# Node stage of a graph-network kernel: one more pipeline stage at each end, layer 2 in blocks of 128 and 44 features

**Trace summary.** The page is one execution under the profiler, slowest core; times in us unless marked ns, Lnnn a source line. Parts: engine busy times, 40 slices in busy tenths (PEclk is TensorE's granted clock), DMA queues, the critical chain, the costliest instruction groups (busy, mean ns, idle before and its releaser), DMA issues.

```text
span 526.1 us, 16623 instructions
## 1 busy us (share of the span) xinstructions
PE 482.1 (92%) x5386; PEld 359.9 (68%) x5386; DVE 432.4 (82%) x1123; ACT 342.3 (65%) x636; POOL 312.4 (59%) x612
## 2 busy tenths in 40 slices
PE   0399999999999999999999999997799999999982
PEld 0288888888888888888888888885655555565441
DVE  4579999999999999999999999998657677667652
ACT  0277767676767676767676767674377777777752
POOL 5748585858585858585858585555254454554531
PEclk9999999999999999999999999999599999999997
DMA  3632613131313131313131316210000000100001
GB/s 102 214 73 71 198 36 116 34 116 34 116 34 116 34 116 34 116 34 116 34 116 34 116 34 181 85 33 1 1 6 21 22 20 22 40 22 21 20 21 39
DMA packets 41083, 34.11 MB, mean 65 GB/s; under 512 B 3647, under 2 KB 39291, under 8 KB 41059
## 3 DMA queue, kind: packets, MB, share of 16 engines
q1 hardware_dynamic: 40203, 33.56, 21.1%
q10 hardware_dynamic: 856, 0.27, 0.2%
HBM read 19.11 MB, written 14.71 MB: 64 GB/s over the span
## 4 chain that ended last, share of the span: by engine, by line
PE 73%; DVE 9%; ACT 6%; POOL 5%; issue 3%; DMA 3%; SPq 0%; DVEq 0%; POOLq 0%
PE ps L898 38%; PE ps L918 11%; PE ps L903 7%; PE ps L1011 5%; PE ps L930 5%; PE ps L889 4%; PE ps L999 3%; POOL yrstd L612 3%; ACT o_sb L494 2%; DVE u L686 2%; ACT nrm L472 2%; DVE ybn L822 2%; ACT z L465 2%; DVE bn L779 1%; DVE y L816 1%
## 5 line engine op out<-in xcount | busy, mean ns | idle before, releaser
L898 PE MATMUL ps<-w2t,h 128*128 128x128 f32 x1664 | 212.9, 282 | 0.2
L898 PEld LDWEIGHTS ps<-w2t,h 128*128 128x128 f32 x1664 | 195.4, 193 | 2.5 <-issue 1.2
L416 ACT ACTIVATE relu<-ps 128x512 f32<-128x512 f32 x208 | 112.9, 595 | 104.8 <-PE ps L903 104.8
L689 DVE SCALAR_TENSOR_TENSOR h<-ps,relu 128x512 f32<-128x512 f32 x208 | 134.0, 686 | 25.3 <-ACT relu L416 23.7
L412 ACT ACTIVATE h<-ps 128x1024 f32<-128x1024 f32 x104 | 106.0, 1019 | 2.7 <-PE ps L889 2.7
L569 POOL TENSOR_TENSOR d_part<-d_sb,zero_pc 128x128 bf16<-128x128 f32 x104 | 45.1, 434 | 92.0 <-ACT d_sb L426 88.9
L918 PE MATMUL ps<-h,onehot 128*32 128x129 f32 x1664 | 67.5, 279 | 2.4 <-DVE accT L723 2.3
L700 DVE TENSOR_TENSOR onehot<-iota,dst_rel 128x256 f32<-128x256 f32 x104 | 66.2, 637 | 1.1 <-issue 1.0
L711 DVE TENSOR_SCALAR cq<-iota,node_q,d_sb 128x49 bf16<-128x49 f32 x104 | 59.1, 568 | 0.9 <-ACT d_sb L426 0.9
L918 PEld LDWEIGHTS ps<-h,onehot 128*32 128x32 f32 x1664 | 39.6, 109 | 29.5 <-issue 29.5
L686 DVE SCALAR_TENSOR_TENSOR u<-z 107x512 f32<-107x512 f32 (+3 forms) x52 | 35.3, 696 | 24.3 <-ACT z L465 22.9
(11 more groups left out here) (84 smaller groups left out, 607.0 us busy)
## 6 DMA issues: line engine op xcount, KB each, us to landing
parts_dram<-ea_part SPq DMA_DIRECT2D x39, 288.0 KB, 2.7
a<-parts_dram SPq DMA_DIRECT2D x104, 108.0 KB
out<-o_sb SPq DMA_DIRECT2D x11, 256.0 KB, 2.2
ea_sb<-in_ea SPq DMA_DIRECT2D x13, 192.0 KB, 3.2
gdst<-in_dst_g SPq DMA_DIRECT2D x1, 416.0 KB
dst_sb<-in_dst_t SPq DMA_DIRECT2D x1, 416.0 KB, 5.2
wu<-in_wu1t SPq DMA_DIRECT2D x1, 214.0 KB
base_b<-base_dram SPq DMA_DIRECT2D x1, 208.0 KB, 3.0
```

The costliest lines, as they stand in the source:

```text
L416: act.activation(relu2[:, j % 2, g, :], ps[:, z2_bank(j, g), :], ACT.Relu, scale=1.0 - SLOPE)\
L689: return dve.scalar_tensor_tensor(out=out_, in0=z, scalar=SLOPE, in1=relu, op0=ALU.mult, op1=ALU.add)
L898: pe.matmul(ps[:, z2_bank(j, g), t * P:(t + 1) * P], h1[:, j % 2, g, t * P:(t + 1) * P], w2t[:, :], start=t == 0, stop=False, skip_group_c ...
```

**Starting point.**

| quantity | value |
|---|---|
| time, median of 3 runs | 528.73 us (528.43 to 530.5) |
| time of the profiled execution | 527.9 us |
| its span | 526.1 us |
| PE (TensorE matmul) busy | 482.1 us, 92% |
| DVE (VectorE) busy | 432.4 us, 82% |
| ACT (ScalarE) busy | 342.3 us, 65% |
| POOL (GpSimd) busy | 312.4 us, 59% |

**Reference program.**

```python
h = leaky(edge_attr @ Wm1.T + bm1)            # 106250 edges, 5 -> 128
h = leaky(h @ Wm2.T + bm2)                    # 128 -> 128
msg = h @ Wm3.T + bm3
aggr = segment_sum(msg, dst, 6250)
cat = concatenate([x, aggr], -1)              # 6250 nodes, 256
nrm = layernorm(cat) * ln_g + ln_b
u = leaky(nrm @ Wu1.T + bu1)                  # 256 -> 214
u = leaky(u @ Wu2.T + bu2)                    # 214 -> 172
y = u @ Wu3.T + bu3                           # 172 -> 128
out = layernorm(x + y)                        # no gain, no bias
```

**Patch.** Only the node stage and the tiles that it uses are changed. The steps run from -3 to SUPERS+2 instead of -3 to SUPERS. In step s TensorE runs layer 1 of group s, layer 3 of s-2, the transposes of s+1, layer 2 of s-1 and the message product of s+3. Layer 2's 172 outputs become one block of 128 features and one of 44, padded with zero weights to 64. The small block is computed for the two halves of a group's nodes separately: the first half in output partitions 0 to 63, the second in 64 to 127, each 256 nodes wide. Layer 3 contracts the 128 features for each of four node tiles and then adds the small block, with weights held in both partition halves; its output covers half of each of two PSUM banks, the small block's sums the first half of one of them. `u1` is double-buffered. VectorE no longer normalises part of group 1. GpSimd sets three pads to zero and SyncE issues four more small loads, both early in the edge loop or before it.

```diff
         lng = sb("lng", [P, 2])
         lnb = sb("lnb", [P, 2])
         wu1 = sb("wu1", [P, 2, U1])
-        wu2 = sb("wu2", [H1, 2, U2])
-        wu3 = sb("wu3", [H2, 2, D])
+        wu2 = sb("wu2", [H1, 2, P + HALF])
+        wu3 = sb("wu3", [P, 2, D])
         bu1c = sb("bu1c", [H1, 2])
-        bu2c = sb("bu2c", [H2, 2])
+        bu2c = sb("bu2c", [P, 2])
         bu3b = sb("bu3b", [P, D])
...
         mrs = sb("mrs", [P, 2, ST])
         nrm = sb("nrm", [P, 2, ST, 2 * D])
         nrmT = sb("nrmT", [P, 2, ST * P])
-        z1, u1 = (sb(n, [H1, 2, ST * P]) for n in ("z1", "u1"))
-        z2, u2 = (sb(n, [H2, 2, ST * P]) for n in ("z2", "u2"))
+        z1 = sb("z1", [H1, 2, ST * P])
+        u1 = sb("u1", [H1, 2, 2, ST * P])
+
+        z2a, u2a = (sb(n, [P, ST * P]) for n in ("z2a", "u2a"))
+        z2b, u2b = (sb(n, [P, ST * HALF]) for n in ("z2b", "u2b"))
         y = sb("y", [P, 2, ST, D])
         ybn = sb("ybn", [P, ST, 6])
...
             for j in range(LAG):
                 step(TURNS + j, j, lambda n, j=j: n > j)
 
-        def node_steps(step, first, last):
-            for s in range(first, last + 1):
-                step(s, s % 2, lambda q, s=s: 0 <= s + q < SUPERS)
+        def node_steps(step):
+
+            for s in range(-3, SUPERS + 3):
+                step(s, lambda q, s=s: 0 <= s + q < SUPERS)
 
         def tiles_of(n):
             return FIRST if n == 0 else ST
 
+        def tail_of(n):
+
+            return (HALF, P) if n == 0 else (P, 2 * P)
+
         def from_tile(n):
             return 0 if n == 0 else n * ST + (FIRST - ST)
+
+
+        layer3 = ps[:, 6:8, :].rearrange("p b n -> p (b n)")[:, 2 * P:6 * P]
 
         block = ctx.enter_context(nc.Block())
 
...
                     act.activation(nrmT[:, h, 0:n], ps[:, 1 + h, 0:n], ACT.Identity,
                                    bias=lnb[:, h:h + 1], scale=lng[:, h:h + 1]).then_inc(nrmT_ready, 1)
 
-            def add_bias(s, done, read, z, bank, bias, rows, ready):
+            def add_bias1(s):
                 n = tiles_of(s) * P
                 for h in range(2):
-                    act.wait_ge(done, 2 * s + h + 1)
+                    act.wait_ge(u1_done, 2 * s + h + 1)
                     if s >= 1:
-                        act.wait_ge(read, 2 * s + h - 1)
-                    act.activation(z[:, h, 0:n], ps[0:rows, bank + h, 0:n], ACT.Identity, bias=bias[:, h:h + 1])\
-                        .then_inc(ready, 1)
+                        act.wait_ge(u1_ready, 2 * s + h - 1)
+                    act.activation(z1[:, h, 0:n], ps[0:H1, 3 + h, 0:n], ACT.Identity, bias=bu1c[:, h:h + 1])\
+                        .then_inc(z1_ready, 1)
+
+            def add_bias2(s):
+                n = tiles_of(s) * P
+                rows, m = tail_of(s)
+                act.wait_ge(u2_done, 2 * s + 1)
+                if s >= 1:
+                    act.wait_ge(u2_ready, 2 * s - 1)
+                act.activation(z2a[:, 0:n], ps[:, 5, 0:n], ACT.Identity, bias=bu2c[:, 0:1]).then_inc(z2_ready, 1)
+                act.wait_ge(u2_done, 2 * s + 2)
+                if s >= 1:
+                    act.wait_ge(u2_ready, 2 * s)
+                act.activation(z2b[0:rows, 0:m], ps[0:rows, 6, 0:m], ACT.Identity, bias=bu2c[0:rows, 1:2])\
+                    .then_inc(z2_ready, 1)
 
             def normalise(n, first):
                 nt, t0, b = tiles_of(n), from_tile(n), n % 2
...
-                    last = scaled(msg[:, b, t, :], t, 1)
-                if not first:
-                    last.then_inc(nrm_ready, 1)
+                    for t in range(nt):
+                        last = scaled(x_sb[:, t0 + t, :], t, 0)
+                else:
+                    for t in range(nt):
+                        last = scaled(msg[:, b, t, :], t, 1)
+                last.then_inc(nrm_ready, 1)
 
             def finish(n):
                 nt, b = tiles_of(n), n % 2
@@ -500,24 +528,21 @@
                     act.dma_start(out[t0 * P:(t0 + nt // 2) * P, :].rearrange("(t p) f -> p t f", p=P),
                                   o_sb[:, b, 0:nt // 2, :]).then_inc(out_stored[b], 16)
 
-            def act_step(s, par, has):
-                if has(0):
-                    scale_nrmT(s)
-                if has(1):
-                    normalise(s + 1, True)
-                if has(0):
-                    add_bias(s, u1_done, u1_ready, z1, 3, bu1c, H1, z1_ready)
-                hurry = s == SUPERS - 1
-                if has(-1) and not hurry:
-                    finish(s - 1)
+            def act_step(s, has):
+                if has(-3):
+                    finish(s - 3)
                 if has(1):
                     normalise(s + 1, False)
                 if has(0):
-                    add_bias(s, u2_done, u2_ready, z2, 5, bu2c, H2, z2_ready)
-                if hurry:
-                    finish(s - 1)
-
-            node_steps(act_step, -2, SUPERS)
+                    add_bias1(s)
+                if has(2):
+                    normalise(s + 2, True)
+                if has(1):
+                    scale_nrmT(s + 1)
+                if has(-1):
+                    add_bias2(s - 1)
+
+            node_steps(act_step)
 
         @block.gpsimd
         def _(pool):
...
                 pool.wait_ge(step, 3 * n + 3)
                 pool.tensor_tensor(m[:, b, 0:nt], m[:, b, 0:nt], r[:, b, 0:nt], ALU.mult).then_inc(done, 1)
 
-            def pool_step(s, par, has):
-                if has(-1):
-                    scales(s - 1, ystats_ready, yrstd_step, out_ready, 1, ymv, yrstd, ymrs, yrstd_ready)
+            def pool_step(s, has):
                 if has(2):
                     scales(s + 2, stats_ready, rstd_step, nrm_ready, 2, mv, rstd, mrs, rstd_ready)
-                if has(0):
-                    add_bu3(s, par)
-
-            node_steps(pool_step, -2, SUPERS)
+                if has(-1):
+                    add_bu3(s - 1)
+                if has(-2):
+                    scales(s - 2, ystats_ready, yrstd_step, out_ready, 1, ymv, yrstd, ymrs, yrstd_ready)
+
+            node_steps(pool_step)
 
         @block.vector
         def _(dve):
...
                     last = dve.bn_aggr(mv[:, t, :], bn[:, t, :])
                 last.then_inc(stats_ready, 1)
 
-            def mlp_leaky(s, z_ready, read, read_per, u, z, ready):
+            def leaky1(s):
                 n = tiles_of(s) * P
+                if s >= 2:
+                    dve.wait_ge(u2_done, 2 * (s - 1))
                 for h in range(2):
-                    if h == 0 and s >= 1:
-                        dve.wait_ge(read, read_per * s)
-                    dve.wait_ge(z_ready, 2 * s + h + 1)
-                    leaky(u[:, h, 0:n], z[:, h, 0:n]).then_inc(ready, 1)
+                    dve.wait_ge(z1_ready, 2 * s + h + 1)
+                    leaky(u1[:, s % 2, h, 0:n], z1[:, h, 0:n]).then_inc(u1_ready, 1)
+
+            def leaky2(s):
+                n = tiles_of(s) * P
+                rows, m = tail_of(s)
+                if s >= 1:
+                    dve.wait_ge(u3_done, s)
+                dve.wait_ge(z2_ready, 2 * s + 1)
+                leaky(u2a[:, 0:n], z2a[:, 0:n]).then_inc(u2_ready, 1)
+                dve.wait_ge(z2_ready, 2 * s + 2)
+                leaky(u2b[0:rows, 0:m], z2b[0:rows, 0:m]).then_inc(u2_ready, 1)
 
             def residual(n):
                 nt, b = tiles_of(n), n % 2
...
                 dve.wait_ge(xb_ready, n + 1)
                 if n >= 2:
                     dve.wait_ge(out_ready, n - 1)
-                dve.tensor_tensor(y[:, b, 0:nt, :], ps[:, 7, 0:nt * P].rearrange("p (t f) -> p t f", f=D),
+                dve.tensor_tensor(y[:, b, 0:nt, :], layer3[:, 0:nt * P].rearrange("p (t f) -> p t f", f=D),
...
                     last = dve.bn_aggr(ymv[:, t, :], ybn[:, t, :])
                 last.then_inc(ystats_ready, 1)
 
-            def normalise_first():
-                dve.wait_ge(rstd_ready, 2)
-                dve.wait_ge(t_done, 2)
-                for t in range(ST):
-                    last = dve.tensor_scalar(nrm[:, 1, t, 0:D], x_sb[:, from_tile(1) + t, :], rstd[:, 1, t:t + 1],
-                                             mrs[:, 1, t:t + 1], ALU.mult, ALU.add)
-                last.then_inc(nrm_ready, 1)
-
             def finish_second_half(b):
                 dve.wait_ge(yrstd_ready, SUPERS)
                 dve.wait_ge(out_stored[b], 16 * ((SUPERS - 1) // 2))
@@ -843,30 +873,25 @@
                                              ymrs[:, b, t:t + 1], ALU.mult, ALU.add)
                 last.then_inc(second_half, 1)
 
-            def dve_step(s, par, has):
-                if has(-1):
-                    residual(s - 1)
-                    dve.wait_ge(ybn_ready, s)
-                if has(2) and s != -2:
-                    x_stats(s + 2)
-                if has(-1):
-                    y_moments(s - 1)
-                if s == SUPERS:
-                    finish_second_half(1 - par)
-                if s == 0:
```

(130 more changed lines are left out.)

**Estimate beforehand.** TensorE's matmuls, about 11 us, bound the old step; a loop of about 9.8 us the new, taken as 10.05. Ten intervals save 12 us, draining costs about 4, net about 9: 519.5 us, range 514.5 to 525.5.

**Effect.** New time over old: 0.972, so faster.

The changed kernel takes 514.37 us (median of 4, 514.09 to 514.59) against 528.85 us before: ratio 0.972, 95% interval 0.9706 to 0.9733. The profiled execution took 514.09 us with a span of 512.2 us, 13.9 us less than before.

A forecast was written before the change was run, and what follows sets the result against it.

The forecast's parts named there:

- less work in layers 2 and 3, by overlapping halves: Node stage on TensorE: two overlapping strips save 0.9 us in layer 2, paired row halves about 0.5 us in layer 3.
- the strongest way to slower: The 44-feature halves don't overlap: step stays at 11.2 us, two extra pipeline stages add 3 us, 532 us; slower 0.04.
- TensorE's work a step: Steady node-stage step: about 11 us of matmuls set it before; about 9.7 us after, and the wait goes.
- the next loop: Node stage, y through scaling, normalising, layer 1's bias and leaky, less statistics: about 9.8 us, becoming the limit.
- 10.05 us for all ten intervals: Node-stage steps: each taken as 10.05 us after the change, ten such intervals saving 12 us.
- Filling: Start of the node-stage pipeline: costs little, since layers 2 and 3 are only postponed.
- Draining: End of the node-stage pipeline: postponed work of layers 2 and 3 comes back, about 4 us later.
- From that y to the end: After the last group's y: the 8.5 us to the end stay.

**Why the prediction had the direction and fell 5 us short.**

**The main cause.** The gain comes from two parts, and the second needs the first. In the kernel before, the chain that ended last runs from y through VectorE, GpSimd and ScalarE and through TensorE only in layer 3 (start us, us, what):

```profile
462.36 0.70 DVE y L816
...
465.76 1.55 POOL yrstd L612
...
468.02 1.25 ACT o_sb L494 x3
...
470.03 0.58 ACT z L465
...
471.55 2.04 PE ps L1011 x16
473.61 0.70 DVE y L816
```

From y to y this is the 11.25 us of the old step. The new program order takes this loop off the critical path: alone it brings the step to 10.42 us, all of it TensorE's work, and the kernel from 528.7 to 523.7 us. The blocks of 128 and 44 with overlapping halves then bring the step to 9.82 us, still TensorE's work, and the kernel to 514.4 us. With the old order the same blocks give nothing, 528.9 us: the loop still takes 10.82 us, and what that gains is for the most part lost again in filling the pipeline (2.3 of 3.1 us in the profiled execution).

**Right: less work in layers 2 and 3, by overlapping halves.** The forecast was 0.9 and 0.5 us a step. End to end on TensorE's chain, layer 2 went from 3.44 us (the new order with the old blocks) to 2.73 us and layer 3 from 1.79 to 1.54. With all nodes in one strip and one row half the step was 11.10 us and the kernel took 531.0 us, so overlap is what makes the blocks pay; the forecast named just this as the strongest way to slower, with 532 us. The Trainium skill, TensorEngine Tiling (Array Packing), section Tiling Modes, says that different tiles of the array can load weights and multiply in parallel; the trace agrees, with 1.01 us for two strips of 256 nodes against 1.86 us for one of 512.

**Right in the sum, wrong in its parts: TensorE's work a step.** It was forecast as 9.7 us and is 9.82. Two errors nearly cancel. The forecast had about 11 us of matmuls set the old step, read from a step of 11.25 us that showed one wait of 0.37 us, with the loop close behind; it was the loop that set it. The same matmuls without waits take 10.42 us, so 0.83 us of the old step was slack. And the blocks save 0.95 us in layers 2 and 3, not 1.4, of which their neighbours give back 0.34: the transposes behind layer 3's row halves went from 0.88 to 1.02 us and the message product behind layer 2's strips from 0.89 to 1.09, with shapes unchanged. The same page's Tiling Modes section says that changing the tiling mode drains TensorE; that fits these two rows, which come right behind such a change. With a single strip and a single row half they took the same 1.09 and 1.02 us, and in the kernel that leaves out layer 3's 64-row matmuls the transposes took 0.90 us, so it is the narrow neighbours and not their overlap; no run here shows a drain by itself.

**Wrong limit, with a number that fitted by luck: the next loop.** The loop from y over the scaling, the normalising of messages and layer 1 was summed to 9.8 us and named as the new limit. The new limit is TensorE's own work, 9.82 us: the trace has no wait on TensorE in the steady part. Leaving out half of layer 2's strips and layer 3's share of the 44 features, about 1.15 us (half of 1.01, and 0.65), brought the step to 9.28 us and no further, and the chain then ran through the message statistics, not through y. So the loops lie about 0.54 us below TensorE's work, and the one that was summed is not the first.

**The step that failed: 10.05 us for all ten intervals.** The sum put 0.25 us on top of its own 9.8 without a term that it stands for, and used the steady value for steps that are not steady. Measured, the ten intervals from layer 1 of group 2 to layer 1 of the last are 95.4 us, not 100.5: seven at 9.82, the first at 9.13, when the groups behind are still small, and the last two at 8.73 and 8.90, when no message product is left. Those three give 3.4 of the missing 5.1 us, and the seven steady ones 1.6. Before the change the same ten intervals took 112.0 us and not ten times 11.25, so they save 16.6 us where the forecast had 12.

**The rest was small.** Filling was expected to cost little and gained 2.3 us, since layer 1 no longer waits for layers 2 and 3 of the group before. Draining was put at 4 us and cost 5.1 us, from layer 1 of the last group to its y. From that y to the end it was 8.43 us, against a forecast of 8.5. These three together cost 2.7 us, 1.3 less than the forecast's 4 us of draining. But the forecast's own 12 less 4 is 8 us, where it said about 9 and took 519.5 us, so it had rounded about as much in its favour. The measured terms add up to the 13.9 us of the profiled executions: 16.6 and 2.3 less 5.1, and 0.1 at the end.

**What to carry to other kernels.**

An engine that shows 10.88 of 11.25 us busy can still be waiting on a loop through the others: the same matmuls with nothing to wait for took 10.42 us. Where two limits lie within a microsecond, relieving the one that binds gains only down to the other (5.0 us here), and relieving the other alone gains nothing, so cost each limit of the new step and judge the pair of changes together. A software pipeline's first and last steps lack some of the work, so sum them one by one instead of multiplying the steady step.

**What the runs showed of the hardware.**

- The clock can eat a part of a small gain: with the blocks alone, TensorE was busy about half of a 4 us stretch (0.98 and 0.94 of 2 us) in filling, and in the 2 us after it the granted clock was 0.50, the level of 1.2 GHz, and layer 3 took 3.3 us instead of 1.8 once. The kernel before, busy for 1.68 and 1.95 us of the same 2 us stretches, kept a granted clock of 1.00.
- Full-size matmuls directly behind narrow ones cost more than behind full-size ones: the message product (eight matmul instructions of 128 x 128, float32) took 1.09 us behind the 64-wide ones and 0.89 us otherwise, and eight transposes behind the 64-row ones 1.02 instead of 0.88 us.
- Fewer rows alone save nothing: layer 3's eight matmul instructions over 64 rows took 1.08 us in one row half, more than the 0.89 us of its eight over 128 rows, and 0.65 us only with the two halves in turn.
